# Moving the attention output's product behind the fourth gate piece, and the next row's quantisation behind the numerator scans

**Profiler page.** How to read it: one execution, slowest core, us unless ns; L and a number is a source line. 1 busy time by engine, 2 the same in 40 slices (tenths; PEclk the granted TensorE clock), 3 DMA queues, 4 the chain that set the end, 5 groups by cost and what they waited for, 6 DMA issues and landing times.

```text
span 2447.4 us, 51506 instructions
## 1 busy us (share of the span) xinstructions
PE 2178.6 (89%) x14272; PEld 1400.7 (57%) x14272; DVE 2139.9 (87%) x3368; ACT 1343.4 (55%) x2792; POOL 1317.4 (54%) x1936
## 2 busy tenths in 40 slices
PE   4425999999999999999999999999999999999987
PEld 1314556665566656665566656665666656666653
DVE  7965999898989989898999989898989989899975
ACT  3455655555655655555555655565555655565421
POOL 6724555565455555665456545655556545655431
PEclk9657999999999999999999999999999999999999
DMA  5400222222222222222222222222222222221221
GB/s 168 161 9 35 49 53 59 68 53 50 59 59 63 57 50 59 63 57 51 59 56 61 61 53 59 63 57 51 59 57 60 61 53 59 63 58 45 50 46 41
DMA packets 302451, 146.84 MB, mean 60 GB/s; under 512 B 266929, under 2 KB 266929, under 8 KB 301113
## 3 DMA queue, kind: packets, MB, share of 16 engines
q1 hardware_dynamic: 295200, 143.01, 24.1%
q10 hardware_dynamic: 6944, 0.29, 0.2%
HBM read 63.47 MB, written 16.86 MB: 33 GB/s over the span
## 4 chain that ended last, share of the span: by engine, by line
DVE 26%; PE 19%; POOL 18%; issue 18%; ACT 6%; DMA 3%; DVEq 1%; POOLq 1%; SPq 1%; ACTq 0%
PE bank L1122 13%; POOL mixed L814 5%; PE bank L1210 4%; DVE nq L355 4%; DVE tq L353 4%; DVE mixed L1076 3%; POOL hx L858 3%; POOL hx L856 3%; DMA h2T<-h2l 3%; ACT hx L933 2%; ACT mixed L894 2%; POOL st L391 2%; DVE amax L345 2%; PE bank L1136 2%; DVE h2l L360 2%
## 5 line engine op out<-in xcount | busy, mean ns | idle before, releaser
L1122 PE MATMUL bank<-w_gu,xT 128*128 128x352 f16 x6144 | 939.2, 313 | 12.3 <-DMA xT<-hxl 11.7
L1122 PEld LDWEIGHTS bank<-w_gu,xT 128*128 128x128 f16 x6144 | 600.4, 98 | 349.6 <-issue 13.0
L1210 PE MATMUL bank<-w_dn,h2T 128*128 128x512 f16 x2112 | 496.5, 390 | 109.9 <-DMA h2T<-h2l 109.9
L1122 PE MATMUL bank<-mixed,w_pr 128*128 128x256 f16 x4608 | 515.8, 273 | 12.6 <-POOL mixed L814 12.4
L1122 PEld LDWEIGHTS bank<-mixed,w_pr 128*128 128x128 f16 x4608 | 451.8, 98 | 71.7 <-ACT mixed L894 12.8
L1210 PEld LDWEIGHTS bank<-w_dn,h2T 128*128 128x128 f16 x2112 | 205.8, 100 | 376.5 <-DMA h2T<-h2l 135.3
L901 ACT ACTIVATE sg<-bank 128x352 f32<-128x352 f32 x256 | 118.5, 463 | 447.7 <-PE bank L1122 447.4
L287 ACT ACTIVATE mixed<-bank,a_now 128x128 f32<-128x128 f32 x768 | 278.5, 555 | 0.0
L287 ACT ACTIVATE before<-bank,a_before 128x128 f32<-128x128 f32 x768 | 273.6, 477 | 1.4 <-PE bank L264 1.3
L871 POOL COPY carry<-num 128x2 f32<-128x2 f32 x64 | 19.0, 298 | 424.9 <-DVE den L1093 424.9
L814 POOL TENSOR_TENSOR mixed<-mixed 128x512 f16<-128x512 f32 x192 | 235.5, 1256 | 11.0 <-ACT mixed L894 11.0
(11 more groups left out here) (118 smaller groups left out, 3157.8 us busy)
## 6 DMA issues: line engine op xcount, KB each, us to landing
xa<-in_L_attn_x_dram SPq DMA_DIRECT2D x64, 256.0 KB, 2.7
x<-in_L_attn_x_dram SPq DMA_DIRECT2D x64, 256.0 KB, 2.7
out_dram<-x SPq DMA_DIRECT2D x64, 256.0 KB, 2.1
tab<-mod_dram SPq DMA_DIRECT2D x8, 1024.0 KB, 4.8
h2T<-h2l SPq DMA_TRANSPOSE x256, 2.7
x<-in_L_wmod_dram SPq DMA_DIRECT2D x3, 1024.0 KB, 5.1
mixed<-in_L_wmod_dram SPq DMA_DIRECT2D x3, 1024.0 KB, 6.2
mixed<-in_L_ffn_w_down_dram SPq DMA_DIRECT2D x4, 704.0 KB, 6.0
```

What stands on the lines that cost most here:

```text
L1122: last = nc.tensor.matmul(out, left[k][a], right[k][b], start=(k == 0 and i == 0), stop=(k == n - 1 and i == 2))
L1210: last = nc.tensor.matmul(ps_o[:, :], h2T[:, a, k, :], w_dn[:, b, k, :], start=(k == 0 and i == 0), stop=(k == IC - 1 and i == 2))
```

**Timings so far.**

| what | before |
|---|---|
| median of three runs | 2453.25 us (2453.02 to 2453.78) |
| profiled execution | 2449.58 us, span 2447.4 us |
| TensorE matmuls, busy | 2178.6 us (89%) |
| VectorE busy | 2139.9 us (87%) |
| ScalarE busy | 1343.4 us (55%) |
| GpSimd busy | 1317.4 us (54%) |
| TensorE in 1339 to 1875 us | 507.96 of 536 us, granted clock 1.00 |
| VectorE in the same stretch | 484.11 us |

**Task.**

```python
def fp4_quant_dequant(x):            # blocks of 16 along the last axis
    scale = jnp.maximum(jnp.max(jnp.abs(xb), axis=-1, keepdims=True) / 6.0, 1e-12)
    xn = xb / scale
    idx = jnp.searchsorted(_MID, jnp.abs(xn))
    return (_GRID[idx] * jnp.sign(xn) * scale).reshape(shape)

def attn(x):
    shifted = one row later, zeros first
    k, v, r = three mixes of x and shifted, each times its weight (r through a sigmoid)
    # scan over the rows:
    #   e = exp(time_first + k_t); out_t = (num + e * v_t) / (den + e)
    #   num, den = td * num + exp(k_t) * v_t, td * den + exp(k_t)
    return (r * wkv) @ Wo.T + bo

def ffn(x):
    gate, y = fp4_linear(x, w_gate), fp4_linear(x, w_up)
    return fp4_linear(silu(gate) * y, w_down)

h = layernorm(x) * (1 + ca) + sa
x = x + ga * attn(h)
h = layernorm(x) * (1 + cb) + sb
x = x + gb * ffn(h)
```

**Patch.** On TensorE the output product `project` moves from between the second and the third gate piece to behind the fourth. On VectorE its eviction and the statistics move behind the third pass of `q1`; the next row's passes 1 to 4 come behind the attention's decay product and numerator scans, and the denominator scans behind the next row's pass 8. On GpSimd the second half's scales come ahead of the second norm's factors. ScalarE's and the DMA queue's lists stay.

```diff
 # GpSimd
                     n = later(g, 1)
+                    if runs(g):
+                        pool.wait_ge(hq_v, nth(pool, hq_v, g, 9))
+                        scale_parts(pool, NBH, 1, SQ, hq_p, lambda k: count(hq_p, g, 3 + k))
                     if runs(n):
                         pool.wait_ge(o_v, nth(pool, o_v, n))
...
-                    if runs(g):
-                        pool.wait_ge(hq_v, nth(pool, hq_v, g, 9))
-                        scale_parts(pool, NBH, 1, SQ, hq_p, lambda k: count(hq_p, g, 3 + k))
 # VectorE
                         q0(3)
+                    if runs(g):
+                        q0(4)
+                    if runs(g):
+                        dve.wait_ge(hq_s, nth(dve, hq_s, g, 1))
+                        q0(5)
+                        gated(g, 2)
+                        q0(6)
...
+                        q0(7)
+                        q0(8)
+                    if runs(o):
+                        dve.wait_ge(fin_v, nth(dve, fin_v, o, 1))
+                        nc.vector.tensor_tensor(x2[:, o[1] % 4, :], fin[:, :], x2[:, o[1] % 4, :], ALU.add).then_inc(fin_v, 1)
+                    if runs(g):
+                        gated(g, 3)
+                        dve.wait_ge(h2_v, nth(dve, h2_v, g, 4))
+                        q1(1)
+                        q1(2)
+                        q1(3)
                     if runs(n):
                         dve.wait_ge(o_t, nth(dve, o_t, n))
...
                     if runs(g):
-                        q0(4)
+                        q1(4)
                     if runs(n):
...
                     if runs(g):
-                        dve.wait_ge(hq_s, nth(dve, hq_s, g, 1))
-                        q0(5)
-                        gated(g, 2)
-                        q0(6)
...
-                        q0(7)
-                        q0(8)
...
-                        gated(g, 3)
-                        dve.wait_ge(h2_v, nth(dve, h2_v, g, 4))
-                        for k in range(1, 5):
-                            q1(k)
-                    if runs(n):
-                        dve.wait_ge(aff_p, nth(dve, aff_p, n))
-                        qx(1)
-                        qx(2)
-                    if runs(g):
                         dve.wait_ge(hq_s, nth(dve, hq_s, g, 2))
                         for k in range(5, 9):
                             q1(k)
-                    if runs(n):
-                        qx(3)
-                        qx(4)
                     if runs(p):
                         wkv_product(p)
+                        for u in range(2):
+                            wkv_scan(p, 0, u)
+                    if runs(n):
+                        dve.wait_ge(aff_p, nth(dve, aff_p, n))
+                        for k in range(1, 5):
+                            qx(k)
...
                     if runs(p):
-                        for k in range(2):
-                            for u in range(2):
-                                wkv_scan(p, k, u)
+                        for u in range(2):
+                            wkv_scan(p, 1, u)
                         wkv_quotient(p)
 # TensorE
                         gate_and_up(g, 1)
+                    if runs(g):
+                        gate_and_up(g, 2)
+                        gate_and_up(g, 3)
                     if runs(n):
                         project(t, n)
-                    if runs(g):
-                        gate_and_up(g, 2)
-                        gate_and_up(g, 3)
```

More of the change, by code:

```diff
@@ L1035, in step @@
                         dve.wait_ge(h2_v, nth(dve, h2_v, g, 4))
-                        for k in range(1, 5):
-                            q1(k)
+                        q1(1)
+                        q1(2)
+                        q1(3)
                     if runs(n):
-                        dve.wait_ge(aff_p, nth(dve, aff_p, n))
-                        qx(1)
-                        qx(2)
+                        dve.wait_ge(o_t, nth(dve, o_t, n))
+                        dve.wait_ge(tab_in, (t + (n[1] // SEQ + 1)) * 16)
+                        nc.vector.scalar_tensor_tensor(tq[:, 0:H], ps_o[:, :], 1.0 / (SQ * SW), tab[:, 1, :],
+                                                       ALU.mult, ALU.mult).then_inc(o_v, 1)
+                    if runs(g):
+                        q1(4)
+                    if runs(n):
+                        dve.wait_ge(o_v, nth(dve, o_v, n, 1))
+                        dve.wait_ge(bias_p, nth(dve, bias_p, n))
+                        nc.vector.tensor_tensor(x2[:, n[1] % 4, :], tq[:, 0:H], x2[:, n[1] % 4, :], ALU.add).then_inc(o_v, 1)
+                        dve.wait_ge(o_v, nth(dve, o_v, n, 2))
+                        if past(later(n, -1)):
+                            dve.wait_ge(o_p, nth(dve, o_p, later(n, -1)))
+                        nc.vector.bn_stats(st2[:, 0:6], x2[:, n[1] % 4, :]).then_inc(o_v, 1)
+                        aggregate(dve, st2, o_v, count(o_v, n, 3))
                     if runs(g):
@@ L1165, in step @@
                         gate_and_up(g, 1)
-                    if runs(n):
-                        project(t, n)
                     if runs(g):
@@ L1170, in step @@
                         gate_and_up(g, 3)
+                    if runs(n):
+                        project(t, n)
                     p = later(g, 3)
```

**After the run.** New time over old: 1.1605, so slower.

The kernel takes 2848.03 us (median of 4 runs, 2847.08 to 2848.61) against 2453.52 us before: a ratio of 1.1605, 95% interval 1.1585 to 1.1625, or 394.5 us more. The profiled execution has a span of 2845.3 us against 2447.4 us.

The account below looks back on a forecast made before the run. The prediction took TensorE to bound the kernel. Its terms made a 42.2 us step instead of 36.1 (34.7 on average); about 7.5 us times 63 steps is 473 us: 2925 us, 8 in 10 between 2820 and 3010.

Parts of the forecast that it names:

- gates' start to the eviction: First half's passes end on GpSimd's scales after 16.5 us; writes, add, gate piece, passes take about 4: 20.5 us.
- eviction to the end of the normalisation: VectorE, GpSimd, ScalarE: eviction, one pass, add, statistics, factors and hx take about 5.8 us.
- from there to the end of the square: ScalarE: from the end of normalisation hx to the end of the second half's square, 2.7 us.
- square to the next gates: VectorE's four passes 2.9, product and numerator scans 2.1, next row's eight passes with square 5.2; transpose about 3 us.
- the circle: One step from gates to next gates: 42.2 us instead of 36.1 in this step, or 34.7 on average.
- a less busy VectorE would speed GpSimd: Condition for a time below 2925 us: VectorE's idleness speeds GpSimd; no size given.
- The changed chain: VectorE evicts late; on ScalarE hx needs that eviction and stands ahead of the square the second half's passes need.
- Its opening: TensorE bounds the steady state; its one regular loss is the down product's wait for transposed h, 1.6 us a step.
- The step that fell: ScalarE not held up, transposed half of h in time: whole 1.6 us wait gone, about 2350 us; faster 0.04.
- TensorE's clock fell in the longer waits: Condition for a time above 2925 us: TensorE's clock falls during longer waits; no size given.

**Why the prediction was right in its size, and where its reason fell short.**

**The main cause.** The attention output of the next row is evicted late on VectorE, 18.6 us after the start of the gate products instead of 10.7, and everything behind it is one chain: statistics, GpSimd's factors, ScalarE's normalisation and square, VectorE's quantising passes, and on to the next row. The chain that ended last (the work that set the end of the execution, followed back) ran through this eviction in 4 of 29 steps before and in all 25 steps after, in the stretch from 1000 to 2000 us, and the step is now as long as this circle, 40.86 us for 34.55. Two kernels that differ only in the place of that eviction with its statistics on VectorE and the order of scales and factors on GpSimd (with the output product early on TensorE in both, and the next row's quantisation late) took 2923.81 us (one run) and 2575.09 us. GpSimd's order is hardly the reason: with the eviction late it stood idle for 2.80 us ahead of the factors, waiting for VectorE's statistics. Without the late eviction, the late quantisation of the next row alone costs 121 us.

**The direction and the size.** The forecast was 2925 us in 2820 to 3010, and 2848.03 us came. It summed the new circle from durations of the trace before, and its terms against one step of the trace after are:

| term | forecast us | measured us |
|---|---|---|
| gates' start to the eviction | 20.5 | 18.6 |
| eviction to the end of the normalisation | 5.8 | 5.8 |
| from there to the end of the square | 2.7 | 2.7 |
| square to the next gates | 13.2 | 14.0 |
| the circle | 42.2 | 41.1 |

Two errors of opposite sign are in it, and by chance they partly cancel.

**The mis-sized term is the first,** by 1.9 us. It took over from the trace before that the scaled write of h's first half starts 16.5 us after the gates. It started after 15.04 us (1448.05 less 1433.01). But this write does not hang on the gates alone: in 13 of 24 stretches from one eviction to the next the chain came to it over VectorE's and GpSimd's lists, without TensorE. Counted from the gates, VectorE was 0.93 us sooner: its reciprocal for the attention's quotient started 0.44 us ahead of them where it had started 0.49 us behind, for the numerator scans no longer stand between the next row's passes and it. The sum added these scans in its last term but kept VectorE's old lag behind the gates in the first. GpSimd's three low parts of the inputs took 3.40 us where they had taken 3.84; that a less busy VectorE would speed GpSimd was among the prediction's reasons for a shorter time, and no run separates it from other causes. The other 0.45 us is the way from that write to the eviction, 3.55 us for about 4. The last term was 0.8 us too short, since 3.98 us passed from the next row's last pass to the gates, where about 3 had been taken for the transpose. With 40.86 for 34.55 us a step, 63 steps make 398 us; 394.5 were measured, 473 forecast.

**Most steps of the mechanism held.** The changed chain was named as it came: VectorE does reach the wait for the square of the second half, 5.34 us a step, and ScalarE's normalisation does stand in front of that square, 8.44 us idle for GpSimd's factors. Its opening, that TensorE bounds the kernel before, is only a part: TensorE was busy for 95% of 800 to 1875 us, but VectorE for 90%, and the chain that ended last went there over long stretches of VectorE's and GpSimd's work too.

**The step that fell is the one on what happens without that hold:** that if ScalarE were not held up so, the transposed half would land in time and the time would be about 2350 us. The prediction held this unlikely for the fixed queue order; with neither of two other orders did it come. With the square alone moved ahead of the normalisation, VectorE's wait for it and most of the down product's wait went, and the kernel took 2826.36 us, 22 us less than the changed kernel. On TensorE 407 us were won at the down product (283.2 of waits, 123.4 of its own time) and 383 us lost at the gates (253.1 of waits, 130.2 of their own time). With the exponential moved too and TensorE kept busy by unused matmuls, ScalarE's list holds nothing of the present row behind the normalisation. The time was still 2715.75 us, the eviction still started 18.55 us after the gates, and the chain that ended last ran through it in all 26 steps of 1000 to 2000 us; in one of them it took 37.13 us for its turn without any work of TensorE. ScalarE's order is a part of the circle; the late eviction makes the circle. The remaining 260 us divide into 63 us of seven long steps, one in eight, which the filling shares in making, and 198 us of the others, which take 37.47 us on average where all 63 before took 34.33. How much of the 198 the filling makes was not separated, for it brings TensorE's own work nearly to the length of the circle.

**The clock.** The prediction said that the time would be longer if TensorE's clock fell in the longer waits. It fell: after 5.30 us of waiting the second part of the down product was granted 0.71 of full speed on average, a part of it at 1.2 and the rest at 2.4 GHz, and its 18 matmuls took 5.64 us. That was not new: before, they took 4.06 us in one step, after 0.35 us of waiting, and 5.75 us at 0.70 in the next, after 1.96 us. The mean matmul of the down product went from 390 to 456 ns. That cost little in the changed kernel, for the chain that ended last went over the down product in only 5 of 24 stretches. It cost much when the wait was moved in front of the gates, by the square put ahead of the normalisation: there the chain went over the gates in 22 of 24 steps, and their 96 matmuls took 17.10 us for 14.49.

**What to carry to other kernels.**

When an instruction is put later in a pipelined loop, follow what hangs on it to the start of the next step and add up the whole circle, for a step that two nearly full engines bounded can become bound by a latency that nobody's busy share shows. Such a circle can close over several engines' lists at once, so a time taken from one event to another in the old trace carries over only if the second really hangs on the first. A wait removed inside such a circle is worth only what the whole circle gets shorter by: look for the next hold on the same in-order list, and for where the idle time goes. Idle time of TensorE was cheaper here ahead of a product that has slack than ahead of one that lies on the circle. And work that is added to keep an engine's clock up counts as work: before a time is taken as a verdict, add it to that engine's own sum.

**What the runs showed of the hardware.**

Idle time of TensorE cost more than itself. With the square ahead of the normalisation and 5.3 us of idleness ahead of the gates, their granted clock was 0.84 and 96 matmuls took 17.02 us; with 20 unused matmuls of 4.48 us in most of that time and 1.82 us left, it was 1.00 and they took 14.49 us. The kernel with these matmuls, 286.7 us more work, was 73 us faster. The Trainium skill (TensorE: Matmul & The Clock Gate, section "HAM oscillation — how this bites in real kernels") tells of the same: a wait for DMA in each turn of a loop lets the gate close, and each turn then starts on the slow clock. The traces agree, with the 17.02 and 14.49 us.

The table load that stands between the normalisation and the exponential took 1.28 us, on the circle in the changed kernel. The Trainium skill (ScalarE: Activation LUTs, section "What ACT_TABLE_LOAD costs") gives about 1283 ns for it, which agrees, and about 1380 ns of drain besides. That second figure isn't seen here: the load starts 0.01 us after the normalisation's end at 1457.39, and the exponential starts at 1458.69, 0.01 us after the load's end.
